# A four-layer graph network rearranged: four score banks, attention columns on VectorE, row scale behind the matmul, fp32 support, relu(x - mean) of the second layer on VectorE

**Trace summary.** How to read it: one execution, slowest core, us unless ns; L and a number is a source line. 1 busy time by engine, 2 the same in 40 slices (tenths; PEclk the granted TensorE clock), 3 DMA queues, 4 the chain that set the end, 5 groups by cost and what they waited for, 6 DMA issues and landing times.

```text
span 105.8 us, 2261 instructions; the slowest of 8 cores (104.7 to 105.8 us)
## 1 busy us (share of the span) xinstructions
PE 93.2 (88%) x792; PEld 82.8 (78%) x792; DVE 72.0 (68%) x214; ACT 65.8 (62%) x152; POOL 55.4 (52%) x152
## 2 busy tenths in 40 slices
PE   6942499999999996899999999788899999999970
PEld 6931399979988784688799978477798999999950
DVE  0407766038565498599999999899999528725380
ACT  5021202359579987696877899999786787275300
POOL 3113034007168999909776799599999960000000
PEclk9999555599999999999999999999999999999999
DMA  2799987991000000000000000000000000000245
GB/s 75 146 251 274 264 195 78 171 175 14 0 0 0 6 0 3 3 9 0 0 0 6 0 0 0 0 0 0 9 0 0 0 3 0 6 0 0 99 147 151
DMA packets 6155, 5.52 MB, mean 52 GB/s; under 512 B 640, under 2 KB 5376, under 8 KB 6144
## 3 DMA queue, kind: packets, MB, share of 16 engines
q1 hardware_dynamic: 6144, 5.38, 22.4%
HBM read 4.33 MB, written 1.05 MB: 51 GB/s over the span
## 4 chain that ended last, share of the span: by engine, by line
PE 51%; POOL 15%; DVE 12%; DMA 7%; SPq 4%; ACT 4%; issue 3%; DVEq 0%; POOLq 0%
PE bank L727 31%; PE score_ps L727 8%; DMA WaT<-w_attT 7%; PE second L727 6%; POOL rstd L373 3%; POOL W_r_lo L355 2%; DVE x_out L711 2%; PE bank L797 2%; ACT xn L458 2%; POOL shift L377 1%; POOL probs L405 1%; DVE probs L659 1%; POOL lapT L395 1%; POOL dinv L391 1%; DVE x_res L690 1%
## 5 line engine op out<-in xcount | busy, mean ns | idle before, releaser
L458 ACT ACTIVATE xn<-x_res,shift,rstd 128x256 f32<-128x256 f32 x24 | 14.4, 601 | 5.0 <-POOL shift L377 4.7
L373 POOL TENSOR_TENSOR rstd<-rstd,minus_half 128x1 f32<-128x1 f32 (+1 forms) x28 | 17.1, 611 | 0.3
L367 POOL TENSOR_TENSOR rstd<-meanvar,eps 128x1 f32<-128x1 f32 (+1 forms) x28 | 5.9, 209 | 16.4 <-DVE meanvar L585 11.7
L628 DVE TENSOR_TENSOR scores_sb<-score_ps,adjT 128x1024 f32<-128x1024 f32 x8 | 9.8, 1221 | 5.8 <-PE score_ps L727 5.6
L568 DVE BATCH_NORM_STATS2 stats<-x_res 128x6 f32<-128x256 f32 x24 | 9.4, 414 | 0.1
L727 PE MATMUL bank<-W_r_hi,hT_r_hi 128*128 128x256 f32 x32 | 9.4, 294 | 0.0
L727 PE MATMUL score_ps<-hT,uT 32*128 32x128 f32 x128 | 9.3, 283 | 0.0
L727 PEld LDWEIGHTS score_ps<-hT,uT 32*128 32x128 f32 x128 | 7.8, 186 | 1.6 <-issue 1.2
L727 PE MATMUL bank<-W_r_hi,hT_r_lo 128*128 128x256 f32 x32 | 8.9, 278 | 0.0
L727 PE MATMUL bank<-W_r_lo,hT_r_hi 128*128 128x256 f32 x32 | 8.9, 278 | 0.0
L483 ACT ACTIVATE scores_sb<-scores_sb 128x1024 f32<-128x1024 f32 x8 | 8.4, 1056 | 0.6 <-DVE scores_sb L628 0.6
(11 more groups left out here) (197 smaller groups left out, 318.6 us busy)
## 6 DMA issues: line engine op xcount, KB each, us to landing
out_x<-x_out SPq DMA_DIRECT2D x8, 128.0 KB, 2.3
x_in<-x SPq DMA_DIRECT2D x3, 256.0 KB, 6.5
W_sb<-w_conv SPq DMA_DIRECT2D x3, 256.0 KB, 8.3
adjT<-adj_t SPq DMA_DIRECT2D x4, 128.0 KB, 6.7
adj_in<-adj SPq DMA_DIRECT2D x4, 128.0 KB, 5.7
x_in<-x SPq DMA_DIRECT2D x2, 128.0 KB, 2.6
Wp_sb<-w_heads SPq DMA_DIRECT2D x1, 256.0 KB, 4.3
WaT<-w_attT SPq DMA_DIRECT2D x1, 256.0 KB, 7.9
```

What stands on the lines that cost most here:

```text
L367: nc.gpsimd.tensor_tensor(inv_std, meanvar[s][:, graphs, 1], eps[:, graphs], ALU.add).then_inc(s_veps[l], 1)
L373: nc.gpsimd.tensor_tensor(inv_std, inv_std, minus_half[:, graphs], ALU.pow).then_inc(s_rstd[l], 1)
L458: nc.scalar.activation(xn[s][:, g, :], x_res[s][:, g, :], function, bias=shift[s][:, g:g + 1], scale=rstd[s][:, g:g + 1]).then_inc(s_norm[ ...
L628: nc.vector.tensor_tensor(masked.rearrange("p r (c n) -> p (r c) n", n=PN), score_ps[:].rearrange("p r (c n) -> p (r c) n", n=PN), adjT[s] ...
```

**Old kernel.**

| what | before |
|---|---|
| time, median of 3 runs | 107.36 us (107.01 to 107.45) |
| profiled execution: its span on the slowest core | 105.8 us (cores from 104.7 to 105.8) |
| TensorE busy | 93.2 us (88%) |
| TensorE weight loads | 82.8 us (78%) |
| VectorE busy | 72.0 us (68%) |
| ScalarE busy | 65.8 us (62%) |
| GpSimd busy | 55.4 us (52%) |
| granted TensorE clock from 10 to 20 us | 0.52 |
| VectorE busy in each 10 us from 50 to 80 us | 9.85, 9.64, 9.78 |
| (x - mean) / std of a graph on VectorE, layer 0 | 0.402 us, 8 times |
| chain that ended last: TensorE, GpSimd, VectorE, DMA | 51%, 15%, 12%, 7% |

**Computes.**

```python
def ln(x): return (x - mean(x)) / sqrt(var(x) + 1e-5)        # over the 256 features

h = relu(ln(x))                                              # layer 0, 8 heads of 32
Xp = h @ Wp[head] + bp ;  Xc = Xp @ C[head].T
x = x + relu(concat_heads(tanh(A * (Xc @ Xp.T)) @ Xp))

h = relu(ln(x))                                              # layer 1
Ah = A + I ;  L = Ah * d[:, None] * d[None, :]               # d = rowsum(Ah) ** -0.5
x = x + L @ (h @ W + b)

h = relu(ln(x)) ;  Wh = h @ Wa                               # layer 2
e = leaky_relu(Wh @ a1 + (Wh @ a2).T, 0.2)
x = x + elu(softmax(where(A > 0.5, e, -9e15), axis=1) @ Wh)

h = relu(ln(x))                                              # layer 3
h = relu(A @ (h @ W1) + b1) ;  h = relu(A @ (h @ W2) + b2)
x = x + (A @ (h @ W3) + b3)
```

**Patch.** The layers compute the same functions. What moves:

- The scores have four PSUM banks and are computed for all heads of a pair at once; the odd graphs of all pairs use those banks after the last mask.
- W a1 and W a2 come from four VectorE products with sums, out of a broadcast copy of a; the transposed copy is not loaded.
- In layers 1 and 2 relu(x - mean) is formed, on VectorE in layer 1 and on ScalarE in layer 2, and 1/std is applied behind the product, where PSUM is read.
- Support 2 and 3 are plain fp32 for one graph at a time, without halves of weights or inputs.
- The first pair is projected graph by graph in fp32; leaky relu is an activation while PSUM is read; the layer norm of layer 0 goes graph by graph.
- START is new, steps of different pairs may overtake one another, and the waits count by a step's place in that order (nth).

```diff
+    normalise1=(23.72, 23.48, 31.37, 30.66, 34.11, 38.56, 37.28, 36.47),
+    att_cols=(17.19,),
+    conv1=(55.43, 72.3, 70.88, 62.48),
+    support2=(58.0, 58.97, 77.61, 78.47, 75.45, 73.72, 66.93, 65.63),
+    residual3=(69.71, 70.08, 86.94, 86.5, 86.07, 84.78, 76.95, 80.86),
+def nth(name, i):
+    return sum(when is not None and when <= START[name][i] for when in START[name])
...
-    WARM_UPS = 12
+    WARM_UPS = 11
...
-        score_ps = ctx.enter_context(nc.psum_tensor("score_ps", [P, HALF, KC * PN], f32))
-        second = [ctx.enter_context(nc.psum_tensor(f"second{s}", [P, PD], f32)) for s in range(STREAMS - HALF)]
-        spare = [t[:] for t in second] + [score_ps[:, r, :] for r in range(HALF)]
+        score_ps = ctx.enter_context(nc.psum_tensor("score_ps", [P, HPC, KC * PN], f32))
+        spare = [score_ps[:, r, :] for r in range(HPC)]
...
-                sp.dma_start(WaT[:], w_attT).then_inc(s_w_attT, 16)
+                sp.dma_start(a_sb[:], a_rows.partition_broadcast(P)).then_inc(s_a, 16)
...
+            def minus_mean(l):                                    # GpSimd, l = 2
+                    nc.gpsimd.tensor_tensor(shift[s][:, g:g + 1], meanvar[s][:, g, 0:1], minus_one[:, 0:1],
+                                            ALU.mult).then_inc(s_negmean[l], 1)
...
-                    act.wait_ge(s_shift[l], q + 1)                # ScalarE, l = 1, 2
-                    nc.scalar.activation(xn[s][:, g, :], x_res[s][:, g, :], function, bias=shift[s][:, g:g + 1],
-                                         scale=rstd[s][:, g:g + 1]).then_inc(s_norm[l], 1)
+            def centre(l):                                        # ScalarE, l = 2
+                    act.wait_ge(s_negmean[l], nth(f"negmean{l}", q))
+                    nc.scalar.activation(xn[s][:, g, :], x_res[s][:, g, :], ACT.Relu,
+                                         bias=shift[s][:, g:g + 1]).then_inc(s_norm[l], 1)
...
+            def centre(l):                                        # VectorE, l = 1
+                    dve.wait_ge(s_var[l], nth(f"variance{l}", q))
+                    nc.vector.tensor_scalar(xn[s][:, g, :], x_res[s][:, g, :], meanvar[s][:, g, 0:1], 0.0,
+                                            ALU.subtract, ALU.max).then_inc(s_norm[l], 1)
...
+                nc.scalar.activation(wh[s][:, g, :], bank_of(q)[:, 0:D + 2], ACT.Identity,
+                                     scale=rstd[s][:, g:g + 1]).then_inc(s_wh, 1)
...
+                nc.scalar.activation(probs[s][:, g, :], bank_of(q)[:, 0:N], ACT.Prelu,
+                                     bias=wh[s][:, g, D + 1:D + 2], alpha=SLOPE).then_inc(s_z, 1)
...
+            def att_columns():                                    # VectorE
+                for k in range(KC):
+                    for t in range(2):
+                        nc.vector.scalar_tensor_tensor(
+                            out=a_products[:, 2 * k + t, :], in0=Wa_sb[:, k, 0:D], scalar=1.0, in1=a_sb[:, t, :], op0=ALU.mult,
+                            op1=ALU.mult, accum_out=Wa_sb[:, k, D + t:D + t + 1]).then_inc(s_wa, 1)
...
+                nc.vector.scalar_tensor_tensor(out=u[s][:, part(g, D)], in0=bank_of(q)[:, 0:D], scalar=rstd[s][:, g:g + 1],
+                                               in1=bg_sb[:, 0, :], op0=ALU.mult, op1=ALU.add).then_inc(s_gcn, 1)
...
-            def leaky(q):
-                nc.vector.scalar_tensor_tensor(out=p, in0=p, scalar=SLOPE, in1=p, op0=ALU.mult,
-                                               op1=ALU.max).then_inc(s_leaky, 1)
-            def conv_halves(l):
-                    nc.vector.tensor_copy(hT_r[s][0][:], hT[s][:]).then_inc(s_conv_hi[l], 1)
-                    nc.vector.tensor_tensor(hT_r[s][1][:], hT[s][:], hT_r[s][0][:].bitcast(f32),
-                                            ALU.subtract).then_inc(s_conv_lo[l], 1)
...
+            def project_first(g):                                 # TensorE
+                for f in range(KC):
+                    for k in range(KC):
+                        last = mm(bank[0][:, PN * f + N * g:PN * f + N * (g + 1)], Wp_sb[:, k, part(f, P)],
+                                  hT[0][:, k, part(g, N)], k == 0, k == KC - 1)
...
+            def scores(s):
+                    pe.wait_ge(s_masked[0], nth("mask_scores0", s - 1))
+                    pe.wait_ge(s_masked[1], nth("mask_scores1", s - 1))
...
-                            pe.wait_ge(s_wa, 1)
-                        if q == PAIR * HALF + 1:
-                            pe.wait_ge(s_masked[1], STREAMS)
+                            pe.wait_ge(s_masked[0], nth("mask_scores0", LAST))
+                            pe.wait_ge(s_masked[1], nth("mask_scores1", LAST))
...
-                        last = by_nodes(bank[s][:, part(g, D)], PAIR * s + g, Wc_r[l + 1], hT_r[s])
+                    for k in range(KC):
+                        last = mm(bank_of(q)[:, 0:D], hT[s][:, k, part(g, N)], Wc_sb[l + 1][:, k, :], k == 0, k == KC - 1)
```

More of the change, by code:

```diff
@@ L29 @@
[L29 to L40, removed]
@@ L77 @@
[L77 to L84, removed]
@@ L93 @@
[L93 to L110, removed]
+    heads_hi=(5.79,),
@@ new lines @@
+    heads_lo=(6.46,),
+    gcn_hi=(19.12,),
+    gcn_lo=(26.6,),
+    att_cols=(17.19,),
+    att_hi=(24.05,),
+    att_lo=(34.18,),
+    conv1_w_hi=(19.64,),
+    conv1_w_lo=(24.03,),
+    bias_less_one=(21.68,),
+    stats0=(3.07, 4.0, 7.06, 7.39, 8.61, 8.28, 9.94, 10.45),
+    variance0=(3.52, 4.45, 7.72, 7.84, 9.05, 8.94, 10.78, 10.9),
+    scale0=(3.73, 4.66, 8.8, 8.04, 10.32, 9.56, 11.87, 11.11),
+    normalise0=(4.56, 5.49, 9.64, 9.16, 11.31, 11.01, 14.15, 16.24),
+    transpose0g=(5.01, 5.94),
@@ new lines @@
+    relu0g=(5.53, 6.46),
+    project0g=(6.25, 7.3),
+    project_out=(8.48, 14.77, 16.98, 23.33),
+    transform=(9.35, 15.95, 19.32, 24.65),
+    transform_out=(10.51, 17.69, 20.48, 25.81),
+    to_nodes=(12.67, 20.72, 26.27, 27.68),
+    nodes_out=(13.34, 21.91, 27.5, 28.92),
+    scores=(11.16, 18.35, 22.58, 26.71),
+    mask_scores0=(12.4, 19.56, 25.1, 29.52),
+    tanh0=(13.82, 20.96, 27.98, 30.86),
+    mask_scores1=(14.77, 20.7, 23.96, 27.99),
+    tanh1=(16.03, 22.38, 26.29, 29.4),
+    attend=(17.25, 23.55, 29.08, 31.99),
@@ new lines @@
+    attend_out=(18.65, 24.86, 30.38, 33.3),
+    back=(20.28, 25.61, 31.03, 33.96),
+    residual0=(21.84, 22.17, 26.58, 26.25, 31.94, 32.36, 35.06, 34.73),
+    degrees=(14.45, 16.86, 15.91, 16.54),
+    adj_mask=(10.27, 18.59, 11.61, 18.77),
+    lap_a=(19.02, 17.31, 20.73, 23.08),
+    lap_b=(22.33, 31.83, 19.97, 18.26),
+    lap_c=(28.57, 32.71, 25.27, 38.45),
+    transpose0=(None, 10.31, 12.13, 16.81),
+    relu0=(None, 10.99, 12.86, 18.17),
+    relu0_lo=(None, 11.79, 13.54, 18.95),
+    project=(None, 13.11, 14.53, 21.16),
@@ L111 @@
+    residual3=(69.71, 70.08, 86.94, 86.5, 86.07, 84.78, 76.95, 80.86),
+    store=(170.99, 170.54, 187.43, 186.98, 186.53, 185.24, 177.41, 181.32),
+    load_x=(0, 1, 3, 5),
+    load_heads=(2,),
     load_transform=(4,),
-    load_adjT=(6, 8, 9, 10),
-    load_att=(7,),
-    load_adj=(11, 12, 13, 14),
+    load_adjT=(6, 8, 10, 12),
+    load_adj=(9, 11, 13, 14),
     load_gcn=(15,),
-    load_convs=(16,),
-)
-def build(nc: bass.Bass, x, adj, adj_t, w_heads, Ct, w_gcn, w_att, w_attT, w_convs, columns, b_gcn, b_out, out):
+    load_att=(16,),
@@ L121, in build, with pair_of @@
+    load_convs=(17,),
+)
+def nth(name, i):
+    return sum(when is not None and when <= START[name][i] for when in START[name])
+def pair_of(name, s):
+    return max(nth(name, 2 * s), nth(name, 2 * s + 1))
+def build(nc: bass.Bass, x, adj, adj_t, w_heads, Ct, w_gcn, w_att, a_rows, w_convs, columns, b_gcn, b_out, out):
     f32 = mybir.dt.float32
@@ L184, in build @@
         Wa_r = halves("Wa_r", [P, KC, D + 2])
-        Wc_r = [halves(f"W{l + 1}_r", [P, KC, D]) for l in range(CONVS)]
-        columns_sb = sb("columns_sb", [P, 5 * KC])
-        bp_sb, b1_sb, b2_sb, a_sb = (columns_sb[:, KC * i:KC * (i + n)] for i, n in ((0, 1), (1, 1), (2, 1), (3, 2)))
+        W1_r = halves("W1_r", [P, KC, D])
+        columns_sb = sb("columns_sb", [P, 3 * KC])
+        bp_sb, b1_sb, b2_sb = (columns_sb[:, KC * i:KC * (i + 1)] for i in range(3))
         bg_sb = sb("bg_sb", [P, 1, D])
@@ L327, in load_convs, with store @@
                 sp.dma_start(b3_sb[:, 0, :], b_out.partition_broadcast(P)).then_inc(s_b_out, 16)
-            def store(s):
-                for g in range(PAIR):
-                    sp.wait_ge(s_res3, PAIR * s + g + 1)
-                    sp.dma_start(out[PAIR * s + g], x_out[s][:, g, :]).then_inc(s_stored, 16)
+            def store(q):
+                s, g = divmod(q, PAIR)
+                sp.wait_ge(s_res3, nth("residual3", q))
+                sp.dma_start(out[q], x_out[s][:, g, :]).then_inc(s_stored, 16)
             walk(dict(load_x=load_x, load_adjT=load_adjT, load_adj=load_adj, store=store),
@@ L465, in project_out @@
-                act.wait_ge(s_projT_ps, s + 1)
```

(127 more changed lines are left out.)

419 lines of the change are left out of this document (211 added, 208 removed).

**Effect.** Run time went down by 7.1%.

| | before | after |
|---|---|---|
| time, median (four runs each) | 107.19 us | 100.02 us |
| ratio of the times | | 0.9293 (95%: 0.9229 to 0.9357) |
| span of the profiled execution, slowest core | 105.8 us | 97.8 us |
| TensorE, VectorE busy | 93.2, 72.0 us | 86.3, 64.2 us |
| ScalarE, GpSimd busy | 65.8, 55.4 us | 61.5, 50.0 us |

The change is faster by 7.1%.

The account below looks back on a forecast made before the run. Three stretches were taken to set the time: TensorE's late start, VectorE from 50 to 80 us, and gapless TensorE from 81 to 100 us. Terms -3 - 3 + 1.5 - 1.5 = -6 gave 101.4 us, range 97 to 105.8.

Parts of the forecast that it names:

- The start: Start of the kernel: first projection near 10.5 us instead of 14.94, about 4 us earlier, counted as 3 us gained.
- The middle: 50 to 80 us: VectorE, nearly always busy, sheds leaky and convolution-input work, adds relu(x - mean); net gain about 3 us.
- Shift and the power also leave the way of two normalisations: 50 to 80 us: shift and power no longer stand ahead of two normalisations; no size given.
- The end: 81 to 100 us, TensorE without a gap: fp32 support adds 2.9 us, about half falls into earlier gaps; loss 1.5 us.
- the same filling: TensorE's gaps before 80 us, filled by running the first pair deep ahead: some 1.5 us back.
- The strongest way to the other side: Five engines: new fixed orders misfit the chip, late tanh or mask blocks odd graphs, fp32 passes add: 109 us; slower 0.11.

**Why the time fell, and how far the forecast had it.**

**The main cause.** TensorE loses less time, at the start to a halved clock and later to waits between steps; its work hardly changes. By an estimate from the paces of the two traces, as a mean over the eight cores, the span fell by 8.8 us, from 105.3 to 96.6: the time without work fell from 24.8 to 20.1 us, the loss by half clock from 3.2 to 0.2 us, and the work from 77.3 to 76.3 us. The kernel's time fell from 107.19 to 100.02 us.

The start is the part whose share is best shown. With the first projection held until 10.1 to 12.1 us instead of 7.3, the changed kernel took 104.0 us, 3.2 us more, and the cores that stayed at half clock until 20 us took 102 us where those that had the full clock back by 15 us took 98.0 and 98.9.

The rest is waits that the change takes out of the chain of steps, and these were priced by putting them back into the changed kernel. With the row scale of layers 1 and 2 ahead of the matmul again, so that GpSimd's power -1/2 (and in layer 2 the shift) stands between the statistics and the normalisation, it took 111.7 us, which is 10.6 us more by the ratios to the kernel before on the same chip (as for the next two). With the results of the convolutions (the products with A in layer 3) rounded again before the support (the products with W2 and W3 behind them), and the halves used by nobody, it took 106.9 us, 6.3 us more. With the scores issued for two heads at a time instead of four it took 101.5 us, about 1 us more and hardly clear of the noise.

These prices do not add up to the gain of 7.2 us and need not: each is the price of breaking an order that was laid out without that wait. The 10.6 us are not what the row scale gained. In the kernel before, ScalarE stood only 4.7 us for the shift, in layers 1 to 3 together; put back into the new order, the same wait held VectorE and ScalarE for 10.5 us. How the gain beyond the start divides among the row scale, the fp32 support and the new order itself is not shown. Two of the parts were also tried alone in the kernel before, and neither made it faster. Fp32 support gave 108.9 against 108.0 us. An earlier first projection gave 109.9 us, because ScalarE then stood for late weights; on the one core where it stood for 2.7 us only, the core took 102.4 us instead of 104.7 to 105.8, so on that one core the part gained alone. What the row scale behind the matmul would bring alone in the old order was not tried, nor what relu(x - mean) on ScalarE instead of VectorE would cost, nor a new order laid out around one of the waits put back; that stays open.

**The forecast** was 101.4 us, within 97 to 105.8, out of four terms (-3, -3, +1.5, -1.5). The time came close; the terms did less well. That the sum came so close is partly luck: two terms rest on mechanisms that the runs do not bear out, and the largest prices that the runs found stand in no term.

- *The start: first projection near 10.5 us, 3 us gained, with the clock perhaps still low.* The projection began at 7.32 us, when the weights of the heads had landed: in plain fp32 it needs no rounded input and no weight remainder, which the forecast overlooked. And the clock stayed at 2.4 GHz: granted 1.00 from 10 to 20 us on the slowest core, where before it was 0.52. Holding the projection until 10.1 to 12.1 us cost 3.2 us. That number is like the forecast's 3 us but measures another step, the one from the forecast's start to the real one; the step from 14.9 to 10.5 us was not measured in the new order. That TensorE is at half rate by default and is released by its own activity is what the Trainium skill states (TensorE: Matmul & The Clock Gate, section "What's actually happening"). The traces agree in part: before, TensorE had stood for 3.0 us until 9.5 us, 0.50 was granted from 10.4 us on, and full clock came back at 20.7 us, behind a run without a gap from 13.1 us. That half rate is the default no run here shows.
- *The middle: 3 us less VectorE work between 50 and 80 us, so 3 us gained.* The work fell by twice that, from 29.3 to 23.3 us busy in this stretch, but counting busy time was the failing step. The two halves of the convolution inputs were entered as a third of 9.1 us of VectorE time. What they cost, put back into the new order, is their place in the chain: 0.44 and 0.70 us behind each other between a convolution and its support. TensorE was then busy for 7.88 of 10 us instead of 10.00, with VectorE idle for 3.9.
- *"Shift and the power also leave the way of two normalisations"* stood in the forecast without a price and without a reason for that. It is the part that the new order can least do without: 10.6 us when put back. The step is small (0.56 us), but it then stood in the chain eleven times, and with the steps around it each round took about 1 us.
- *The end: fp32 support adds 2.9 us, half of it hidden, and the same filling gives 1.5 back.* The pace was right: 0.86 us for a graph against 0.68 to 0.72, in sum 2.6 us. That a true fp32 product takes four passes is also what the Trainium skill states (FP8 and Floating Point Precision, section "TensorE Precision Notes"); against the three rounded passes of this kernel that would be a ratio of 1.33, an estimate from that page, and in the trace it is 0.86 to 0.70, 1.2. Alone in the old kernel the fp32 support costs 0.65%. The filling came out larger than forecast: between 60 and 80 us TensorE did 19.0 us of work instead of 15.8 (by the same paces).
- *The strongest way to the other side: fixed orders that do not fit the chip.* The last mask came earlier, not later (36.6 instead of 47.9 us), so it did not block the odd graphs. But one misfit came: on the slowest core VectorE stood for 5.0 us for the attention weights, which land at 24 us. Moving the steps that wait for late weights out of the way gained nothing (100.6 us).

**What to carry to other kernels.**

Where engines run fixed orders, price a step by whether an engine stands until it is done, not by its busy time: a 0.56 us step on a half-idle engine, put back into this order, cost 10.6 us, while another part added 2.6 us of matmul time and the kernel was still faster. A scale that commutes with a product can stand behind it, where other work hides the engine that computes it. In the changed kernel the same power still stands in the chain four times, in layer 3, whose scale was not moved. And when several waits stand behind one another, taking away one of them alone may gain nothing, because the next one takes it up: test parts by undoing them in the new kernel as well as by doing them alone in the old one, and take neither price for the part's share of the gain.

**What the runs showed of the hardware.**

- An idle stretch of TensorE can cost twice. With the steps that wait for late weights moved back in the changed kernel, seven cores kept the full clock and took 95.2 to 96.7 us; on the eighth TensorE stood for 1.8 us until 26.7 us, the granted clock fell to 0.73 between 25 and 30 us, and that core took 98.6 us and set the time of the chip. It need not: on the slowest core of the changed kernel TensorE stood for 3.3 us until 26.6 us and kept 1.00.
- Score matmuls over 32 rows go side by side: 16 records for two heads at a time took 1.09 us before, 32 records for four heads 1.17 us after.
- While small vectors were copied to all partitions straight from memory (the attention vectors and a bias), between 14 and 20 us of the changed kernel, the transfers moved 65 to 81 GB/s with the DMA engines at 0.78 to 1.26 of full by the profile, and 146 and 360 GB/s in the next 4 us. That is seen in one trace and was not taken apart.
